# Cutting the edges of a four-layer graph network into 49 groups of 128-row columns instead of 50 groups of 125-row columns

## What was changed

A column now has 128 edges: C = 196, G = 49. 25,000 edges are 127 full partitions of 196 and one of 108 (REST), so the loads of the edge lists are cut in two rectangles, and an attribute load takes 128 rows where the group lies within the first 108 columns (27 groups) and 127 rows after that. The stages that were written for an even number of turns are rewritten for an odd one. One residual block is started after each of the 49 turns of e2.

```diff
-EP = 125
-C = E // EP
+C = -(-E // (P * 4)) * 4
+FULL = E // C
+REST = E - FULL * C
 J = 4
 G = C // J
...
         def edge_rows(a, g):
 
-            return a.rearrange("(p c) f -> p c f", p=EP)[:, bass.ds(g * J, J), :]
+            rows = P if (g + 1) * J <= REST else FULL
+            return bass.AP(a.tensor, a.offset + g * J * A, [[C * A, rows], [A, J], [1, A]])
+
+        def edge_columns(a, start, stop, rows):
+
+            return bass.AP(a.tensor, a.offset + start, [[C, rows], [1, stop - start]])
...
-                sp.dma_start(tile[0:EP, :], a.rearrange("(p c) -> p c", p=EP)).then_inc(s_e, 16)
-            sp.dma_start(nrm[0:EP, :], edge_weight1.rearrange("(p c) o -> p (c o)", p=EP)).then_inc(s_e, 16)
+                sp.dma_start(tile[:, 0:REST], edge_columns(a, 0, REST, P)).then_inc(s_e, 16)
+                sp.dma_start(tile[0:FULL, REST:C], edge_columns(a, REST, C, FULL)).then_inc(s_e, 16)
+            sp.dma_start(nrm[:, 0:REST], edge_columns(edge_weight1, 0, REST, P)).then_inc(s_e, 16)
+            sp.dma_start(nrm[0:FULL, REST:C], edge_columns(edge_weight1, REST, C, FULL)).then_inc(s_e, 16)
...
-                sp.dma_start(at[0:EP, tr.s, :, 0:A], edge_rows(edge_attr, tr.t)).then_inc(q1["attr_in"][tr.s], 16)
+                rows = edge_rows(edge_attr, tr.t)
+                sp.dma_start(at[0:rows.shape[0], tr.s, :, 0:A], rows).then_inc(q1["attr_in"][tr.s], 16)
...
-            for i in range(G // 2):
-                for s in range(2):
-                    tr = Turn(i, s)
-                    for attr_tr in attr_starts(True, tr.t + 1):
+            for t in range(G + 1):
+                if t < G:
+                    tr = Turn(t // 2, t % 2)
+                    for attr_tr in attr_starts(True, t + 1):
                         attr_loads(attr_tr)
                     tr.again(sp, q2["dst_eq"])
                     ends_of(tr, dst_b, ENDS_DST, q2["ends_in"])
                     tr.again(sp, q2["v"])
-                    sp.dma_start(flat(fa, s), group_rows(xsrc, tr)).then_inc(q2["x_in"][s], 16)
-                    if tr.t >= 1:
-                        x1_loads(tr.t - 1)
+                    sp.dma_start(flat(fa, tr.s), group_rows(xsrc, tr)).then_inc(q2["x_in"][tr.s], 16)
+                if 1 <= t <= FB:
+                    x1_loads(t - 1)
...
-            with act.Fori(0, G // 2) as i:
-                for s in range(2):
-                    tr = Turn(i, s)
+            def attention(st):
+                tr = st.tile(0)
+                s = tr.s
+                if tr:
...
+            pipeline(act, attention, G, 0, 0)
```

More of the change, by code:

```diff
@@ L40 @@
 NB = 8
-EP = 125
-C = E // EP
+C = -(-E // (P * 4)) * 4
+FULL = E // C
+REST = E - FULL * C
 J = 4
 G = C // J
-PAIRS = G // 2
 DUMMY = J * P
@@ L157, in edge_steps @@
     pipeline(eng, step, G, 1, 1)
-def pair_steps(eng, step, ahead=0):
-    pipeline(eng, step, PAIRS, ahead, 0)
 def written_out(step, count, ahead, behind=0):
@@ L490, in same @@
             return {k: k for k in keys.split()}
-        in_first = (G // 2 + 1) // 2 * 2
+        in_first = sum(t // 2 % 2 == 0 for t in range(G))
         q0x = [phase("e0", in_first, "", {"x_in": "gathered", "x_out": "rows_saved"}),
@@ L593, in edges_1 @@
                         fill_part(sp, agg1, row1_flat, D, n, s_fill1)
-            assert FILL_TURNS == G - 1
+            assert FILL_TURNS <= G and REST % J == 0
             for t in range(G):
@@ L658, in _, with kept_rows @@
             node_steps(sp, node_io)
-            with sp.Fori(0, G // 2) as i:
-                for s in range(2):
-                    tr = Turn(i, s)
-                    tr.now(sp, q3["hs_in"], 64)
-                    sp.dma_start(hsrc[bass.ds(tr.t, 1), :, :].rearrange("o p f -> (o p) f"), fa[:, s, :, :].rearrange("p j f -> p (j f)")).then_inc(q3["h_out"][s], 16)
+            def kept_rows(st):
+                tr = st.tile(0)
+                tr.now(sp, q3["hs_in"], 64)
+                sp.dma_start(group_rows(hsrc, tr), flat(fa, tr.s)).then_inc(q3["h_out"][tr.s], 16)
+            written_out(kept_rows, G, 0)
             q3["h_out"].all(sp, 16)
             q3["dif"].all(sp)
[L668 to L676, removed]
+            for t in range(G):
+                tr = Turn(t // 2, t % 2)
+                tr.again(sp, q4["src_hot"])
+                ends_of(tr, src_b, ENDS_SRC_P, q4["src_in"])
+                tr.again(sp, q4["dst_eq"])
+                ends_of(tr, dst_b, ENDS_DST, q4["ends_in"])
+                tr.again(sp, q4["msg"])
+                sp.dma_start(flat(fa, tr.s), group_rows(hsrc, tr)).then_inc(q4["h_in"][tr.s], 16)
             q4["added"].all(sp, 64)
@@ L709, in _ @@
                                     pattern=[[1, P]], channel_multiplier=-1).then_inc(s_const, 1)
-            pool.wait_ge(s_e, 16 * 7)
+            pool.wait_ge(s_e, 16 * 14)
             def column(tile, t, j):
@@ L916, in _ @@
             dve.wait_ge(s_at, 1)
-            nc.vector.memset(at[0:EP, :, :, A:AW], 1.0).then_inc(s_at, 1)
+            nc.vector.memset(at[:, :, :, A:AW], 1.0).then_inc(s_at, 1)
             dve.wait_ge(s_const, 5)
@@ L921, in _ @@
             nc.vector.tensor_copy(numbers[:], numbers_i[:])
-            dve.wait_ge(s_e, 16 * 7)
+            dve.wait_ge(s_e, 16 * 14)
             for k, tile in ((SRC, src_s), (DST, dst_s), (ETYPE, et_i), (NORM, nrm), (EW, ew_s)):
@@ L1417, in distances, with where_equal @@
                 last.then_inc(s_abs[tr.s], 1)
-            def where_equal(tr, equal_done, count=0):
-                act.wait_ge(s_abs[tr.s], tr.i + (count + 1))
+            def where_equal(tr, equal_done, count=(0, 0)):
+                act.wait_ge(s_abs[tr.s], tr.i + (count[tr.s] + 1))
                 for k in range(J):
@@ L1597, in edges_4 @@
                     where_equal(nxt, q4["dst_eq"], E4_BEFORE)
-            E4_BEFORE = G // 2
+            E4_BEFORE = ((G + 1) // 2, G // 2)
             edge_steps(act, edges_4)
@@ L1750, in _ @@
             q1["y_read_scalar"].all(pe, J)
-            attr_starts(False, G - 2)[0].now(pe, q1["attr_kept"])
+            [attr_tr for t in range(G) for attr_tr in attr_starts(False, t)][-1].now(pe, q1["attr_kept"])
             def edges_2(st):
```

## The program it belongs to

```python
# layer 0: relational convolution
msg = sum_b(h[src] @ weight[b] * w_comp[etype][:, b]) * norm
x = layernorm(x + relu(segment_sum(msg, dst) + bias))
# layer 1: weighted sum, then a linear map
x = layernorm(x + segment_sum(edge_weight * x[src], dst) @ W.T + b)
# layer 2: attributes averaged by src, node MLPs with a gate
agg = scatter_mean(edge_attr, src)
h = relu([x, agg] @ W1 + b1) @ W2 + b2
h = h * sigmoid(h @ Wa + ba)
x = layernorm(x + relu([x, h] @ W3 + b3) @ W4 + b4)
# layer 3: attention normalized over the edges of a source
att = sigmoid(relu(relu((h[src] - h[dst]) @ W1 + b1) @ W2 + b2))
msg = (att / segment_sum(att, src)[src]) * h[src]
x = layernorm(x + segment_sum(msg, dst))
```

## The kernel as it stood

| what | value |
|---|---|
| time, median of 3 runs | 5563.31 us (5554.18 to 5567.35) |
| the profiled execution's own time | 5563.59 us |
| its span | 5561.8 us |
| TensorE matmul busy | 4208.1 us (76%) |
| VectorE busy | 4291.8 us (77%) |
| ScalarE busy | 3172.2 us (57%) |
| GpSimd busy | 3955.1 us (71%) |
| DMA | 843.09 MB in 416682 packets, 152 GB/s |

### One profiled run, no edit

The page is one execution under the profiler, slowest core; times in us unless marked ns, Lnnn a source line. Parts: engine busy times, 40 slices in busy tenths (PEclk is TensorE's granted clock), DMA queues, the critical chain, the costliest instruction groups (busy, mean ns, idle before and its releaser), DMA issues.

```text
span 5561.8 us, 94628 instructions
## 1 busy us (share of the span) xinstructions
PE 4208.1 (76%) x22525; PEld 3327.5 (60%) x22525; DVE 4291.8 (77%) x12012; ACT 3172.2 (57%) x6822; POOL 3955.1 (71%) x7373
## 2 busy tenths in 40 slices
PE   4599996555555399999999999999978888777200
PEld 3478885444444377777777777777744446666100
DVE  8877776888887589999999999999954445555577
ACT  0088884333333278888888888888841114444466
POOL 6646777788777777777777777777777774555544
PEclk6599997666666699999999999999989999999655
DMA  8898975888887622222222222222212223444588
GB/s 289 305 348 242 260 150 130 234 239 236 234 244 218 160 79 92 92 92 90 87 92 92 88 89 92 92 90 87 92 59 78 77 78 92 93 96 91 168 306 289
DMA packets 416682, 843.09 MB, mean 152 GB/s; under 512 B 106079, under 2 KB 212458, under 8 KB 372586
## 3 DMA queue, kind: packets, MB, share of 16 engines
q1 hardware_dynamic: 256842, 634.49, 33.1%
q0 software_dynamic: 140800, 101.79, 12.7%
q10 hardware_dynamic: 18848, 104.72, 4.8%
HBM read 468.58 MB, written 372.20 MB: 151 GB/s over the span
## 4 chain that ended last, share of the span: by engine, by line
PE 37%; POOL 11%; DMA 8%; issue 4%; DVE 2%; ACT 1%; SPq 0%; POOLq 0%; DVEq 0%; ACTq 0%
PE yB L1614 14%; PE yA L1614 11%; PE bk L1614 9%; POOL x L724 4%; DMA x<-fd,uniq 4%; PE bk L1625 3%; POOL fb L720 3%; DMA fb<-x,dst_x 2%; DMA row<-x 2%; POOL fa L720 2%; ACT big L1608 1%; DVE f_st L1330 1%; DVE fc L1264 0%; PE yA L1850 0%; POOL f_y L896 0%
## 5 line engine op out<-in xcount | busy, mean ns | idle before, releaser
L724 POOL DMA_INDIRECT agg<-fd,uniq x400 | 684.5, 1711 | 256.9 <-issue 194.6
L724 POOL DMA_INDIRECT x<-fd,uniq x200 | 314.0, 1570 | 278.4 <-DMA x<-fd,uniq 171.2
L1533 ACT ACTIVATE x2s<-vb,nbias,nry 128x128 f32<-128x128 f32 x784 | 323.5, 483 | 294.4 <-POOL fd L838 259.6
L1614 PE MATMUL bk<-fc,big 128*128 128x128 f32 x3200 | 391.3, 282 | 52.0 <-ACT fd L1591 46.9
L1625 PE MATMUL bk<-ident,fc 128*128 128x128 f32 x400 | 88.6, 361 | 445.8 <-DVE fc L1127 408.8
L1614 PEld LDWEIGHTS bk<-fc,big 128*128 128x128 f32 x3200 | 375.7, 196 | 72.0 <-issue 35.3
L724 POOL DMA_INDIRECT attr<-ag,uniq x200 | 330.5, 1652 | 116.1 <-issue 78.3
L1614 PEld LDWEIGHTS bk<-w4s,prod 128*128 128x128 f32 x3136 | 365.5, 192 | 63.2 <-issue 34.7
L1614 PE MATMUL bk<-w4s,prod 128*128 128x128 f32 x3136 | 397.8, 280 | 4.5 <-DVE t L1190 2.8
L838 POOL TENSOR_TENSOR fd<-x2s,b4b 128x512 f32<-128x512 f32 x196 | 343.2, 1751 | 24.9 <-issue 24.7
L1625 PEld LDWEIGHTS bk<-ident,fc 128*128 128x128 f32 x400 | 58.3, 183 | 458.0 <-DVE fc L1127 417.5
(11 more groups left out here) (290 smaller groups left out, 14350.0 us busy)
## 6 DMA issues: line engine op xcount, KB each, us to landing
agg<-row ACTq DMA_DIRECT2D x49, 1024.0 KB
agg<-row SPq DMA_DIRECT2D x49, 1024.0 KB, 6.5
fa<-x SPq DMA_DIRECT2D x196, 256.0 KB, 2.6
fc<-agg SPq DMA_DIRECT2D x196, 256.0 KB, 2.9
x<-fe SPq DMA_DIRECT2D x196, 256.0 KB, 2.3
out_dram<-big SPq DMA_DIRECT2D x49, 1024.0 KB, 4.8
rr_low<-ends SPq DMA_DIRECT2D x150, 256.0 KB, 3.9
attr<-zeros SPq DMA_DIRECT2D x49, 776.0 KB, 8.4
```

Of the source, the lines that this page charges most:

```text
L724: nc.gpsimd.indirect_dma_start(tab, bass.IndirectOffsetOnAxis(unique(tr.t, j, v), 0), tiles[j], None, compute_op=ALU.add).then_inc(done, 16)
L1533: last = nc.scalar.activation(x2s[:, tr.s, j, :], vb[:, tr.s, j, :], ACT.Identity, bias=nbias[:, before.s, 0, j:j + 1], scale=nry[:, befor ...
L1614: return nc.tensor.matmul(o, l, r, start=(k == 0), stop=(k == n - 1))
```

## Timing with the edit

The kernel now needs 0.84% more time.

| what | before | after |
|---|---|---|
| median of 13 runs of each | 5555.51 us | 5596.61 us |
| ratio after/before (95% interval) | | 1.0084 (1.0057 to 1.0110) |
| span of the profiled execution | 5561.8 us | 5592.6 us |
| its own time | 5563.59 us | 5594.51 us |

The change made the kernel slower by about 41 us; 44 us faster was predicted. The engines did do less work, as the page after shows: VectorE falls from 4291.8 to 4265.1 us, GpSimd from 3955.1 to 3899.8 us. So the lost time is waiting.

A forecast was written before the change was run, and what follows sets the result against it. Edge stages were taken to be bound by their number of whole turns, run one after another. 4.8 + 13.4 + 8 + 10.2 + 11.0 - 3 = 44.4 us off gave 5519 us, range 5502 to 5534.

The forecast's parts named there:

- The attribute loads over 127 partitions I expect to be hidden: Attribute loads after the change: no row showed an engine waiting long for them, so no cost was charged.
- strongest way to a slower kernel: Layer 1: badly spread loads land late, each of 49 turns grows over 1 us, about 5575 us; slower given 0.03.
- a turn should not get dearer: All edge stages: 128 partitions were already driven, with 125 real rows and 3 dummies, so turns keep their cost.
- The gain of 8 us in layer 1: Layer 1: only the last turn, without a residual block, goes; credited 8 us, under half of a 20 us turn.
- The start, charged with 3 us: Edge-list loads at the start: seven become fourteen in shorter pieces and VectorE waits for the last; 3 us lost.
- 4.8 us from the row numbering: Row numbering (tile uniq): 50 results in 233.8 us, so one turn fewer saves 4.8 us.
- 10.2 us from the attention stage: Attention stage (tile sm): 498.2 us for 49 intervals, so one turn fewer saves 10.2 us.
- 13.4 us from layer 0: Layer 0: some 36 late turns with attribute sums take 483 us; one of these goes, saving 13.4 us.
- 11.0 us from the last adds: Last adding stage: 200 adds in 546.4 us, 49 and three quarters turns; one turn fewer saves 11.0 us.
- The node stage was to keep its length: Node stage: the cut from 50 to 49 turns leaves its length unchanged, so no gain or loss was counted.

## Looking back

### Why the prediction was wrong

It forecast 5519 us, 44 us off; measured were 5596.61 us against 5555.51 us, ratio 1.0084 (1.0057 to 1.0110).

**The main cause: loads over 127 partitions run on about one DMA engine.** The change cuts 25,000 edges into 127 full partitions and one of 108, so 22 attribute loads and the second half of each edge list cover 127 partitions. In 12 us inside such an attribute load SyncE's queue kept 0.74 of one of the 16 DMA engines busy. Its packets run one after another, 508 at 0.024 us, 12 to 15 us, with never more than two in flight (begun and not yet ended); a load over 128 takes 1.2 to 3.7 us with 13 to 23 in flight. SyncE's next issue takes 14 to 20 us instead of mostly 4 to 5 with the 125 partitions before, and the loads of the residual blocks of layer 1 stand behind it. With nothing but the attribute loads cut at partition 112, into 112 and 15 rows, the kernel took 5560.92 us, and layer 1 (last layer-0 product to first node-stage product) went from 1098.1 to 1061.1 us. With the loads at the start cut as well it took 5552.69 us. And the kernel before, told to read only 113 rows in these loads, became slower (5625.95 us, ratio 1.0106, 1.0025 to 1.0187), with a tenth fewer bytes; its profiled execution had layer 1 at 1100.0 us instead of 1074.4. The Trainium skill, "DMA: Bandwidth & Descriptors", section "Why a DMA increments its semaphore by 16 and not by 1", says that such a DMA uses the largest number of engines up to 16 that divides the slowest dimension of both sides, and names 127 partitions as a case of one. By that rule 125 partitions get 5 engines, 128 and 112 get 16, 15 get 15 and 113 get one; the packets in flight here (two at most with 127 and 113, 7 to 10 with 125, 13 to 23 with 128) agree.

Step by step:

- "The attribute loads over 127 partitions I expect to be hidden, since no row shows an engine waiting long for them." This is the step that failed; it put the cost of these loads at nothing. No engine waited for an attribute load after the change either. What came late were other loads in the same sequence of SyncE: VectorE's waits for residual rows in layer 1 rose from 96.5 to 145.0 us, and layer 1 grew by 23.7 us. The prediction did name badly spread loads as its strongest way to a slower kernel, at 5575 us, and gave all slower outcomes 3 chances in 100. But it had the attribute loads themselves landing late, in all 49 turns; what came late were the loads behind them, in the 22 turns with 127 rows.
- "All 128 partitions were already driven before (125 real rows and 3 dummies), so a turn should not get dearer." This held in the row numbering (228.4 us over 48 intervals, 233.8 over 49, 4.8 us a turn both times) and in the attention stage (487.7 over 48, 498.2 over 49, 10.2 us). In layer 1 one run speaks against it: with the edges of three partitions (500 of 25,000) left out and turned into dummies, and the attribute loads cut, layer 1 took 1031.0 us, where three kernels with all edges and the same attribute loads took 1061.1 to 1067.4. Which of the gathers, adds or waits is dearer by real rows is not shown.
- The gain of 8 us in layer 1, for the one turn that goes: the stretch grew by 23.7 us. With the attribute loads cut it shrank by 13.3 us (1074.4 to 1061.1), by 7.0 with the loads at the start cut as well. That is near 8, but no proof of it: the cut loads are also faster than the 125-row loads before (mostly 1.5 to 3 us against 2.4 to 4.7), and real rows may cost what the step above says. No run parts these three.
- The start, charged with 3 us for twice as many loads in shorter pieces: the right sign, a fifth of the size, for it took 15.2 us more. The cost is the seven 127-row loads, not the number or the shortness of pieces. With these loads cut (21 loads in place of 14) the first numbering came at 31.7 us, where the kernel before had it at 31.3.
- 4.8 us from the row numbering and 10.2 us from the attention stage: right, measured 5.4 and 10.5.
- 13.4 us from layer 0: 9.2 measured, and 4.6 of that was given back in the gap ahead of it (18.1 to 22.7 us).
- 11.0 us from the last adds: wrong sign, 7.9 us more. One turn is gone, but the others went from 11.0 us (546.4 / 49.75) to 11.4 (554.3 / 48.75). The five variants of the changed kernel that were run, all with 49 groups, have the stage between 548.9 and 566.5 us, whether loads are cut or not, so this is a second loss of some 20 us against the forecast, and its cause is open: leaving out the edges of three partitions, or declaring two tables in their old size, did not bring it back.
- The node stage was to keep its length, and was 6.6 us longer. With the attribute loads alone cut it took 2157.1 us, but the four other variants with 49 groups have 2164.6 to 2167.7 us, and the two kernels with 50 groups (the one before and the one with 113 rows) 2160.1 and 2160.2. So some 5 to 7 us may belong to the change; why is open.

So even with the 127-row loads cut, no difference from the kernel before is shown (ratio 0.9972, 0.9936 to 1.0009), and the 0.8% that was forecast did not come. In the profiled execution of that kernel the numbering, layer 1 and attention together gave 22.6 us, and layer 0 with the gap ahead of it 5.4; the last adds took 20.1 us of that back and the node stage 7.0.

### What to carry to other kernels

Before changing how many partitions a load covers, look at how the partition count divides: 112 + 15 in two loads beat 127 in one by 36 us here, although both move the same bytes. A load that no engine waits for still holds up every load that is issued behind it from the same engine; read the issue times on SyncE's own timeline, not only the waits of the engines that compute. And one turn fewer in 50 is a saving only where the turn keeps its length: the last adds went from 11.0 to 11.4 us a turn, and took back all that their missing turn was to give.

### What the runs showed of the hardware that was not expected

- A load with a tenth fewer rows can take three to four times as long: 113 rows 10 to 15 us, 125 rows mostly 2.4 to 4.7 us, in the same kernel.
- The price is paid by the issue after the load: the first 127-row load itself was issued in 0.74 us, the next load in 19.01 us.
- With the edges of three partitions of 128 left out and turned into dummies, layer 1 took 1031.0 us instead of 1061.1 to 1067.4 us, at the same number of gathers and adds (one run against three). What a dummy row saves there was not measured by itself.
